# Token rounding one head earlier on ScalarE, and both halves of its remainder on VectorE

### What is the reference?

```
x = x + tanh(g_xattn) * attention(ctx, layernorm(x))
x = x + tanh(g_ffn)   * moe(layernorm(x))

attention: xn = layernorm(ctx) * gamma_media + beta_media       # 77 rows
           ln = layernorm(latents) * gamma_lat + beta_lat       # 256 rows
           q = ln @ Wq + bq;  k, v = split(concat(xn, ln) @ Wkv + bkv)
           8 heads of 128: softmax(q k^T / sqrt(128)) v, then @ Wo + bo
moe:       8 experts in 2 groups, 2 experts chosen per token within the better group,
           plus a shared expert that every token passes
```

### What does the change do?

ACT rounds the next image's tokens at the end of head 4, right behind `turned_tokens` (in image 0: of head 5), and no longer in head 5 (6) between `q_hi` and `ph`. DVE's `tokens_lo` covers both halves in one operation of 668 columns, in the head where its half stood, and adds FC = 2 to `lnlo_ready`. POOL's `tokens_lo` is gone. Lines behind it move up by 4 to 6. PE's and SP's instructions stay as they are.

```diff
--- before.py
+++ after.py
@@ -34,8 +34,8 @@
 TT = TOK // P
 STEPS = BATCH * HEADS
 VGROUPS = 6
-FIRST = dict(recip=1, z0=2, z12=3, turn0=4, turn1=5, hi=6, lo=6, media=4)
-LATER = dict(recip=0, z0=1, z12=2, turn0=3, turn1=4, hi=5, lo=5, media=3)
+FIRST = dict(recip=1, z0=2, z12=3, turn0=4, turn1=5, hi=5, lo=6, media=4)
+LATER = dict(recip=0, z0=1, z12=2, turn0=3, turn1=4, hi=4, lo=5, media=3)
 VG_FIRST = {0: 1, 1: 2, 2: 3, 3: 4, 5: 5}
 VG_LATER = {0: 2, 2: 3, 3: 4, 5: 5}
 SCALE = float(DH) ** -0.5
@@ -457,10 +457,6 @@
                 pool.tensor_tensor(choice2[:, :, :], choice2[:, :, :], pick2[:, :].unsqueeze(2).to_broadcast([P, 2 * TT, 4]),
                                    ALU.mult).then_inc(compared, 1)
 
-            def tokens_lo(b, q):
-                pool.wait_ge(lnhi_ready, b + 1)
-                pool.tensor_tensor(ln_lo[:, q, 1, :], lnf[:, 1, :], ln_hi[:, q, 1, :].bitcast(F32), ALU.subtract).then_inc(lnlo_ready, 1)
-
             def break_ties(b):
 
                 pool.wait_ge(judged, JUDGED * (b - 2) + 8)
@@ -536,8 +532,6 @@
                 if h == 5 and _live(b - 2, ROUTED):
                     mask_groups(b)
                     copy_rows(b)
-                if h == _when(b)["lo"] and _live(b + 1, BATCH):
-                    tokens_lo(b + 1, 1 - q)
                 if h == 6 and _live(b - 2, ROUTED):
                     break_ties(b)
                 if h == 7 and _live(b - 2, ROUTED):
@@ -695,8 +689,6 @@
                     q_part(s + 1, (h + 1) % 2, (h + 1) % HEADS)
                 if h == 3 and _live(b - 3, ROUTED):
                     copy_info(b)
-                if h == _when(b)["hi"] and _live(b + 1, BATCH):
-                    tokens_hi(b + 1, 1 - q)
                 if _live(s, STEPS):
                     probabilities_hi(b, h)
                 if h == 7 and _live(b - 1, ROUTED):
@@ -706,6 +698,8 @@
                 for c in range(FC):
                     if h == _when(b)["turn%d" % c] and _live(b + 1, BATCH):
                         turned_tokens(b + 1, c)
+                if h == _when(b)["hi"] and _live(b + 1, BATCH):
+                    tokens_hi(b + 1, 1 - q)
                 if h == 6 and _live(b - 1, ROUTED):
                     normalise2(b)
                 if h == 1 and _live(b - 2, ROUTED):
@@ -851,7 +845,7 @@
 
             def tokens_lo(b, q):
                 dve.wait_ge(lnhi_ready, b + 1)
-                dve.tensor_tensor(ln_lo[:, q, 0, :], lnf[:, 0, :], ln_hi[:, q, 0, :].bitcast(F32), ALU.subtract).then_inc(lnlo_ready, 1)
+                dve.tensor_tensor(ln_lo[:, q, :, :], lnf[:, :, :], ln_hi[:, q, :, :].bitcast(F32), ALU.subtract).then_inc(lnlo_ready, FC)
 
             def k_part(u, par, h):
                 dve.wait_ge(khi_ready, u + 1)
```

### What does the profiler show before the change?

One profiled execution on the slowest core, in us unless ns is written; L12 is line 12 of the kernel. 1 busy time (PEld: TensorE's weight loads), 2 busy tenths in 40 slices (PEclk: granted clock), 3 DMA queues, 4 the chain that ended last, 5 costly groups with the idle time before them and its releaser, 6 DMA issues. The chain is left out here.

```text
span 1015.8 us, 23567 instructions
## 1 busy us (share of the span) xinstructions
PE 905.9 (89%) x6288; PEld 835.3 (82%) x6288; DVE 688.8 (68%) x1846; ACT 661.1 (65%) x1699; POOL 691.7 (68%) x1045
## 2 busy tenths in 40 slices
PE   4899999898989899898989898989898968989996
PEld 4789989797978888797979797979797957889985
DVE  5666677667676767585858585867675755867765
ACT  5778787676676758585858585867575754255643
POOL 3876676857576767676767666767667684677576
PEclk9999999999999989899999898999898979999998
DMA  6656586434343424242424243434253454899692
GB/s 198 166 109 171 148 157 163 87 75 96 56 115 57 108 54 115 55 115 48 115 53 113 52 105 67 105 65 101 56 101 64 87 117 133 256 303 298 195 298 98
DMA packets 255700, 123.79 MB, mean 122 GB/s; under 512 B 213740, under 2 KB 235487, under 8 KB 255584
## 3 DMA queue, kind: packets, MB, share of 16 engines
q1 hardware_dynamic: 244864, 101.18, 43.4%
q0 software_dynamic: 8064, 21.25, 5.7%
q10 hardware_dynamic: 2656, 0.14, 0.2%
HBM read 39.87 MB, written 33.63 MB: 72 GB/s over the span
## 5 line engine op out<-in xcount | busy, mean ns | idle before, releaser
L513 POOL TENSOR_TENSOR pn<-prob,rinv 128x333 f32<-128x333 f32 x256 | 185.2, 747 | 209.0 <-DVE rinv L1075 208.4
L520 POOL TENSOR_TENSOR pl<-pn,ph 128x333 f16<-128x333 f32 x256 | 199.3, 802 | 0.9 <-ACT ph L670 0.8
L670 ACT ACTIVATE ph<-prob,rinv 128x333 f16<-128x333 f32 x256 | 134.5, 587 | 45.3 <-DVE rinv L1075 45.3
L1243 PE MATMUL ps_g<-w_hi,ln_hi 128*128 128x512 f32 (+1 forms) x192 | 85.5, 445 | 60.2 <-POOL ln_lo L462 60.2
L872 DVE SCALAR_TENSOR_TENSOR v_lo<-ps_g,vscale,v_hi 128x512 f16<-128x512 f32 (+1 forms) x96 | 71.9, 749 | 99.1 <-ACT v_hi L662 99.1
L676 ACT ACTIVATE prob<-ps_s,nmax 128x333 f32<-128x333 f32 x128 | 69.3, 542 | 91.7 <-DVE nmax L878 91.6
L1243 PE MATMUL ps_ar<-pth,v_hi 128*128 128x256 f16 (+1 forms) x384 | 108.9, 284 | 1.2 <-DVE o_lo L1038 1.2
L1243 PE MATMUL ps_ar<-ptl,v_hi 128*128 128x256 f16 (+1 forms) x384 | 106.6, 278 | 0.0
L1243 PE MATMUL ps_ar<-pth,v_lo 128*128 128x256 f16 (+1 forms) x384 | 106.5, 277 | 0.0
L688 ACT ACTIVATE o_hi<-ps_ar,bvs 128x256 fp32r<-128x256 f32 x128 | 61.5, 481 | 53.7 <-PE ps_ar L1243 48.8
L1243 PEld LDWEIGHTS ps_g<-w_hi,ln_hi 128*128 128x128 f32 (+1 forms) x192 | 36.7, 191 | 69.3 <-issue 51.8
(11 more groups left out here) (391 smaller groups left out, 3240.4 us busy)
## 6 DMA issues: line engine op xcount, KB each, us to landing
xin<-by_first SPq DMA_DIRECT2D x32, 130.0 KB
xin<-by_second SPq DMA_DIRECT2D x14, 260.0 KB
x_all<-in_x_dram SPq DMA_DIRECT2D x7, 512.0 KB, 4.8
rows_turned<-x2t_hi SPq DMA_DIRECT2D x13, 256.0 KB, 2.4
rows_turned<-x2t_lo SPq DMA_DIRECT2D x13, 256.0 KB, 2.4
w_hi<-rows_turned SPq DMA_DIRECT2D x13, 256.0 KB, 3.4
w_lo<-rows_turned SPq DMA_DIRECT2D x13, 256.0 KB, 4.0
x_all<-by_first SPq DMA_DIRECT2D x12, 260.0 KB
```

The source lines that it names most:

```text
L513: pool.tensor_tensor(pn[:, i, 0:KEYS], prob[:, h % 2, i, 0:KEYS], rinv[:, h % 2, i:i + 1].to_broadcast([P, KEYS]), ALU.mult).then_inc(norm ...
L520: pool.tensor_tensor(pl[:, h % 2, i, 0:KEYS], pn[:, i, 0:KEYS], ph[:, h % 2, i, 0:KEYS], ALU.subtract).then_inc(pl_ready, 1)
L670: act.activation(ph[:, par, i, 0:KEYS], prob[:, par, i, 0:KEYS], ACT.Identity, scale=rinv[:, par, i:i + 1]).then_inc(ph_ready, 1)
L1243: mm = pe.matmul(out, a, m, start=first and n == 1, stop=last and n == 3 * len(pairs))
```

### What were the times without the change?

| | |
|---|---|
| median of 3 runs | 1016.04 us (1012.89 to 1018.23) |
| the profiled execution, its own time | 1017.57 us |
| its span, first to last instruction | 1015.8 us |
| mean granted clock of PE | 0.951 |
| busy: PE, DVE, ACT, POOL | 905.9, 688.8, 661.1, 691.7 us |
| POOL, subtraction L462 | 15 times, 14.7 us |
| DVE, subtraction L854 | 15 times, 8.5 us |
| ACT, rounding L642 | 15 times, 11.7 us |

### What did the forecast say?

TensorE's wait for POOL's late `ln_lo` was taken as the bound. 12 x (4.75 - 1.5) = 39 us, plus 2.9 for short waits, less 1.5 for POOL, gave about 40 us off 1017.57: 977 us, range 961 to 994.

### What happened to the run time?

Faster: a run takes 3.6% less time than it did.

| | before | with the change |
|---|---|---|
| median | 1015.02 us (4 runs, 1012.89 to 1018.23) | 978.59 us (4 runs, 976.22 to 980.56) |
| ratio | | 0.9637, interval 0.9602 to 0.9673 |
| span of the profiled execution | 1015.8 us | 977.5 us |
| its own time | 1017.57 us | 979.23 us |
| mean granted clock of PE | 0.951 | 0.972 |

A forecast was written before the change was run, and what follows sets the result against it.

The forecast's parts named there:

- What bounds the kernel: TensorE waits in head 6 for POOL's late half of `ln_lo`: 60.2 us in 13 places, twelve of 4.93 us each.
- What is late next: Before the scores of head 7, TensorE's wait of 2.2 to 2.4 us replaces 4.96 us; mean full-clock gain 4.75 us.
- the chain: In head 6 VectorE's `shift` waits for POOL's `rstd`, 3.31 us; then come `rinv`, `k_lo` and `q_lo` for head 7.
- VectorE's operation: VectorE's `ln_lo` grows from 334 to 668 columns and takes 0.85 us, between 0.51 and 1.02; the extra 0.34 is covered.
- the charge to POOL: `ln_lo` overlaps the start of POOL's addition by 0.12 us per image, 1.5 us in all; bounds nothing to 10 us.
- signs of being wrong: Head 6 waits for VectorE's `v_lo` or `ln_lo`, waiting head 6 scores, or `rstd` over 18.2 us after head 3's `pn`.
- The rival of the two engines that hold each other up: `ln_lo` after 455.03 waits for POOL's addition, `rstd` comes 0.85 us later, clock always falls: 994 us; chance 0.12.
- The clock: After the shorter wait before head 7, the clock falls in two images of three, costing 1.5 us per image; ends 0, 2.2.
- The rival in which the low clock lasts: Clock stays low through heads 7 and 0, about 11 us; images lose 5.5 and win 4.75: 1024 us; chance 0.05.
- The sum: Twelve images gain 39 us, short waits 2.9, less 1.5 for POOL: about 40 us off 1017.57, so 977 us.
- the two short waits: Waits of 1.84 us in the first image (K projection) and 1.08 us at 151.22 go whole: 2.9 us.

### Why was the prediction right?

*What bounds the kernel.* Right. Taking POOL's half away gives the whole gain, moving the rounding none of it.

*What is late next.* Right, in place and size: twelve waits of 1.8 to 2.4 us for `q_lo` where 2.2 to 2.4 had been worked out. One link of the chain was missed: beside `rstd`, VectorE waits there for the group mask, and it took both to be early before the wait went. It made no difference to the time forecast, since `choice` stands directly behind `rstd` on POOL. The wait of `shift` for `rstd` was to stay at 3.3 us; it is 1.9 to 3.0 us in these images, because VectorE itself comes later behind the longer `ln_lo`.

*VectorE's operation.* 0.85 us was right for an `ln_lo` that nothing holds up, as the run with the rounding in head 5 shows. With the change it takes 2.6 us. The term that was mis-sized is the charge to POOL: 0.12 us per image had been forecast, 0.46 us measured, still inside the bounds of nothing and 0.85. The forecast had counted the addition at 455.03 and not the send in front of it (453.89 to 455.04), beside which most of `ln_lo` was to lie. Two of its signs of being wrong came out in small: `rstd` 18.6 us behind `pn` of head 3 where 18.2 was the limit, and the short wait for `v_lo` of VectorE in head 6. The rival of the two engines that hold each other up came true in its mechanism, without `ln_lo` coming after the addition, which was its condition. The Trainium skill (SBUF — State Buffer, Who interferes with whom) has the one that starts second wait until the first is through. The trace agrees where `ln_lo` starts first, the send taking 1.56 us. It does not agree in the other order: the addition began at 436.70, after `ln_lo` at 436.14, and went ahead of it, and at 734.20 neither side waited. The hold-up did not add up to the rival's 994 us, because POOL lost 0.46 us and not 0.85, and the clock did not fall everywhere.

*The clock.* Two images of three had been assumed, seven of twelve it was: in five the clock is low from the first score matmuls on, in two it falls a little later, in five it stays. The length of the idle time alone, by which the forecast had gone (1.85 us against 2.24), does not decide it: after 2.41 to 2.44 us the clock falls in six images and stays in four. Between the scores of heads 7 and 0 the twelve images take 7.08 us in the mean, 1.0 us more than the 6.08 taken from the earlier trace rows, where 1.5 had been charged. The rival in which the low clock lasts needed more than 4.75 us of loss in an image; the most is 8.94 - 6.14 = 2.80 us, behind the scores at 544.57. (Its 11 us of low clock would have covered about one head and not the two that it names.)

*The sum.* 40 us forecast, 38.3 us between the spans. The first matmuls of the scores of head 7 in images 3 and 14, before and then with the change:

```profile
206.51 0.40 PE L1243 MATMUL ps_s<-k_hi,q_hi 128*128 128x334 f32 x1
...
780.38 0.40 PE L1243 MATMUL ps_s<-k_hi,q_hi 128*128 128x334 f32 x1
```

```profile
198.34 0.42 PE L1237 MATMUL ps_s<-k_hi,q_hi 128*128 128x334 f32 x1 [2.16 <-DVE q_lo L858]
...
742.64 0.42 PE L1237 MATMUL ps_s<-k_hi,q_hi 128*128 128x334 f32 x1 [1.81 <-DVE q_lo L858]
```

Up to image 3 the gain is 206.51 - 198.34 = 8.2 us: 4.9 in that image and 3.3 in the two short waits, where 2.9 had been forecast. Then come eleven images of 573.87 / 11 = 52.17 us before and 544.30 / 11 = 49.48 us now, 2.69 us each, with 3.13 forecast (4.75 less 1.5 for the clock and 0.12 for POOL). Taken from scores to scores, head 6 gains 4.26 us, where 4.75 - 0.12 = 4.63 had been forecast; POOL's 0.34 us more is about that difference. Head 7 loses 1.09 us to the clock in these eleven images, 0.41 less than charged. Head 0 loses 0.41, a term that the forecast left out. The other heads lose 0.07. So it is partly luck that the sum is only 2 us off: the clock charged too much makes up for the term left out. That term comes from the loops: every second image they start over, and VectorE then stands still without waiting for anyone that the profile shows. After the change:

```profile
501.78 0.74 DVE L866 SCALAR_TENSOR_TENSOR v_lo<-ps_g,vscale,v_hi 128x512 f16<-128x512 f32 x1
505.31 0.50 DVE L872 TENSOR_REDUCE nmax<-ps_s 128x1 f32<-128x333 f32 x1 [2.79 <-issue]
```

Before, in the same place:

```profile
527.48 0.51 DVE L878 TENSOR_REDUCE nmax<-ps_s 128x1 f32<-128x333 f32 x1 [2.37 <-issue]
```

The idle time was there before, in the same four places, but head 0 took 6.5 us in all of them. After the change, in the image at 494.56, with a full clock, head 0 takes 508.72 - 500.70 = 8.02 us, and 6.5 us in images where no loop starts over. Three images pay these 1.5 us, 0.4 us per image in the mean. In the fourth, with the low clock, it is hidden: 7.61 + 6.54 us at 595.26, 6.14 + 8.02 us at 494.56, the same sum. There, and only there, the clock costs nothing.

### What carries over to other kernels?

When a result is late because of its place in one engine's list, moving its input forward does nothing; move the result to another engine or up the list. Before taking a wait away, walk on from the waiting engine's next instructions and count every other wait that stands in the same place, since one that ends at the same time keeps the whole stall. Of two operations that hold each other up, when each starts decides who pays: here 0.6 us on the send or on the `pn` behind it, and in one image neither.

### What did the runs show of the hardware?

- An indirect DMA on POOL and a VectorE subtraction with both inputs in SBUF can hold each other up, and their starts decide how. With an `ln_lo` of 0.86 us that starts 0.14 us ahead of it, the send takes 1.56 us instead of 0.97. An `ln_lo` that starts 0.39 to 0.45 us into the send takes 2.58 to 2.65 us and ends 0.74 us behind the addition that follows the send. One that starts 0.22 us into the send takes 0.84 us, and the send 0.97.
- The granted clock after equal idle times of TensorE, 2.43 and 2.44 us, was 0.54 in one image and 1.00 in another of the same run. 228 matmuls whose result nobody reads, in twelve places that left 0.35 us or less of idle time ahead of the scores, kept it at 1.00 in the 6 us behind all twelve, and the time fell by 8 us.
- VectorE stood still for 2.4 to 2.8 us in the four places where its hardware loop started over, waiting for nothing that the profile shows.
